# When ScalarE copies the values of a retention slot, and where it cuts the next image

## The diff under test

`read_v` of a slot after the first waits for the projection of that slot instead of its rotation, and `rotate` waits for `read_v`. In ScalarE's order within a slot, `cut_image` goes from the front to behind the copy of the turned queries and keys, which leaves it in front of the square.

```diff
             def read_v(j, t):
-                act.wait_ge(s_rot, at(j, NSLOT, t + 1))
+
+                if t:
+                    act.wait_ge(s_qkv, at(j, NSLOT, t + 1))
+                else:
+                    act.wait_ge(s_rot, at(j, NSLOT, t + 1))
...
             def retention(j):
                 for k in range(NSLOT + 1):
-                    for n, first_slot in enumerate((5, 11)):
-                        if not is_last(j) and 0 <= k - first_slot < WB:
-                            cut_image((j[0], j[1] + 1), n, k - first_slot)
                     if 1 <= k < NSLOT:
                         read_v(j, k)
                     if k >= 1:
...
                         nc.scalar.activation(QKT[:, t % QRING, :, :, :].rearrange("p c a l -> p (c a l)"),
                                              pt[:, :], ACT.Copy).then_inc(s_qkt, 1)
+                    for n, first_slot in enumerate((5, 11)):
+                        if not is_last(j) and 0 <= k - first_slot < WB:
+                            cut_image((j[0], j[1] + 1), n, k - first_slot)
                     if k >= 8 and k % 4 == 0:
                         square(j, 1, k // 4 - 2)
...
             def rotate(j, t):
                 ring = t % 2
                 dve.wait_ge(s_qkv, at(j, NSLOT, t + 1))
+                if t:
+                    dve.wait_ge(s_v, at(j, NSLOT, t + 1))
```

## The computation

```python
x = layernorm(h)
Q = xpos_rope(x @ W_Q); K = xpos_rope(x @ W_K, downscale=True); V = x @ W_V
ret = einsum('bnd,bmd->bnm', Q, K) * D      # D[n, m] = gamma ** (n - m) for n >= m, else 0
h = h + einsum('bnm,bmv->bnv', ret, V)
```

## Baseline

| | |
|---|---|
| median of 3 runs | 684.97 us (684.4 to 685.47) |
| the profiled execution's own time | 681.22 us |
| its span in the profile | 679.4 us |
| TensorE matmul busy | 559.8 us, 82% |
| VectorE busy | 511.9 us, 75% |
| GpSimd busy | 361.3 us, 53% |
| ScalarE busy | 339.3 us, 50% |
| granted TensorE clock, mean | 0.94 |

### Its profile

How to read it: one execution, slowest core, us unless ns; L and a number is a source line. 1 busy time by engine, 2 the same in 40 slices (tenths; PEclk the granted TensorE clock), 3 DMA queues, 4 the chain that set the end, 5 groups by cost and what they waited for, 6 DMA issues and landing times. The chain is left out here.

```text
span 679.4 us, 21481 instructions
## 1 busy us (share of the span) xinstructions
PE 559.8 (82%) x8664; PEld 440.5 (65%) x8664; DVE 511.9 (75%) x1179; ACT 339.3 (50%) x652; POOL 361.3 (53%) x255
## 2 busy tenths in 40 slices
PE   3982379999887989899887989899878998874686
PEld 1662268767766768757766777767666777753565
DVE  1442858967888889966888789966898789877666
ACT  3742324457566724466466734376557622343334
POOL 0001835789327545899127455899039346889000
PEclk9997589999998999999898999999998999977769
DMA  6316201001170511001161411002160410000005
GB/s 198 143 70 127 63 25 65 2 2 50 50 153 23 136 33 66 2 2 60 50 143 64 95 33 64 3 2 70 57 126 2 95 33 3 2 2 1 1 2 124
DMA packets 77669, 38.09 MB, mean 56 GB/s; under 512 B 69382, under 2 KB 76166, under 8 KB 76294
## 3 DMA queue, kind: packets, MB, share of 16 engines
q1 hardware_dynamic: 77314, 36.02, 20.4%
q10 hardware_dynamic: 260, 0.72, 0.3%
HBM read 19.95 MB, written 16.78 MB: 54 GB/s over the span
## 5 line engine op out<-in xcount | busy, mean ns | idle before, releaser
L486 POOL TENSOR_TENSOR st<-st,half 128x16 f32<-128x16 f32 x32 | 96.2, 3009 | 18.3 <-DVE st L780 17.9
L513 POOL TENSOR_TENSOR qk<-terms 128x256 f32<-128x256 f32 x64 | 46.7, 729 | 106.3 <-DVE terms L972 104.9
L715 ACT ACTIVATE terms<-ps,b1t 128x512 f32<-128x512 f32 x128 | 80.6, 682 | 36.8 <-PE ps L1478 36.8
L481 POOL TENSOR_TENSOR xn<-X,st 128x1024 f32<-128x1024 f32 x23 | 43.7, 1900 | 92.1 <-DVE st L773 92.1
L672 ACT ACTIVATE V<-pa 128x256 f32<-128x256 f32 x61 | 23.4, 384 | 130.4 <-DVE terms L972 107.3
L1478 PE MATMUL ps<-xT,w1t 64*128 64x256 f32 x512 | 80.1, 436 | 0.0
L1510 PE MATMUL pa<-w2t,terms 128*64 128x64 f32 x2048 | 77.0, 230 | 0.0
L808 DVE TENSOR_TENSOR taps<-ps,cst 126x320 f32<-126x320 f32 (+1 forms) x104 | 45.6, 479 | 41.1 <-PE ps L1305 40.8
L1510 PEld LDWEIGHTS pa<-w2t,terms 128*64 128x64 f32 x2048 | 74.2, 146 | 0.0
L1344 PE MATMUL pa<-wproj,xT 64*128 64x192 f32 x488 | 56.9, 350 | 20.7 <-ACT V L672 19.0
L970 DVE TENSOR_TENSOR terms<-pa,cos_t 128x512 f32<-128x512 f32 x61 | 42.2, 691 | 21.9 <-PE pa L1344 18.6
(11 more groups left out here) (178 smaller groups left out, 1240.2 us busy)
## 6 DMA issues: line engine op xcount, KB each, us to landing
X<-h_scratch SPq DMA_DIRECT2D x32, 256.0 KB, 4.8
out_dram<-yraw SPq DMA_DIRECT2D x32, 256.0 KB
h_scratch<-strip SPq DMA_DIRECT2D x48, 160.0 KB, 1.8
sq<-in_x_dram SPq DMA_DIRECT2D x7, 1024.0 KB, 5.0
yraw<-in_x_dram SPq DMA_DIRECT2D x1, 1024.0 KB, 7.1
cos_t<-in_position_tables_dram SPq DMA_DIRECT2D x1, 1024.0 KB, 6.1
sin_t<-in_position_tables_dram SPq DMA_DIRECT2D x1, 1024.0 KB, 8.1
cst<-in_small_constants_dram ACTq DMA_DIRECT2D x1, 695.5 KB
```

What stands on the lines that cost most here:

```text
L481: nc.gpsimd.tensor_tensor(quarter(xn, q), quarter(X, q), each_feature(stat(q, 1)), ALU.subtract).then_inc(s_cent, 1)
L486: nc.gpsimd.tensor_tensor(st[:, q, 4, :], st[:, q, 3, :], half[:, 0:2 * CQ], ALU.pow).then_inc(s_rstd, 1)
L513: nc.gpsimd.tensor_tensor(o[:, :, 0, :, :], a[:, :, 0, :, :], b[:, :, 0, :, :], ALU.subtract)
L715: nc.scalar.activation(hid[:, k % 2, h, :, :], ps[:, 2 * (k % 2):2 * (k % 2) + 2, 256 * h:256 * h + 256], ACT.Gelu_apprx_tanh, bias=b1t[:, ...
```

## Timing with the edit

Run time went up by 1.2%.

The changed kernel takes 692.25 us (median of 4 runs, 690.89 to 694.43), the kernel before 684.68 us (4 runs, 681.98 to 685.47). The ratio is 1.0122 with a 95% interval of 1.0087 to 1.0157: slower by 6 to 11 us. The direction was forecast, the size was not: 688.4 us was predicted, and 691.5 us was the top of the range.

The account below looks back on a forecast made before the run. It took retention's serial cycle of rotation, copy and projection as the bound, with VectorE full in layer norm slots. 4 x 0.35 + 6 x 0.55 = 4.7 us, 3.5 counted, gave 688.4 us, range 684.2 to 691.5 us.

Parts of the forecast that it names:

- TensorE's waits are no gain to be had: Retention: the 0.45 us TensorE gains at each wait become a wait of the rotation for the copy; VectorE gains nothing.
- A swapped cycle of the same length, paid for once on entry: Retention, rotation to next rotation: 2.84 us instead of 2.87 us, the copy's 0.43 us paid about once per pair.
- Entry: Start of each pair's retention: the rotation starts later, behind the values copy, counted as 4 x 0.35 us.
- The pieces of the next image: ScalarE, two slots of three pairs: piece (0.67 us) before square (1.06 us) delays values copy and rotation, 6 x 0.55 us.
- Only 3.5 of 4.7 us counted as reaching the end: Whole kernel: of the 4.7 us summed for four pairs' retention, 3.5 us were counted as lengthening the run.
- The strongest way to the other side: Retention: TensorE's order sets the pace, 25 waits give back 0.45 us each, about 674 us; faster by over 0.2%: 0.15.

## Looking back

### Why the prediction had the direction right and the size wrong

**Main cause.** VectorE's rotation (its products with the cosine and sine tables) is on the path that sets the retention's pace, and with ScalarE's copy of the values ahead of it each pair's last rotation starts 1.33 to 1.9 us later after the pair's first: 6.9 us in four pairs, against 7.6 us between the medians (684.68 and 692.25 us). By origin, four pairs together: about 1.9 us because the rotation of slot 1 starts behind the copy (0.47 us each), about 3.0 us because instructions were released later through the order and number of waits in front of them (three times 0.16 to 0.17 us and five times about 0.05 us per pair), about 2.05 us because the copy is held up behind ScalarE's square in two slots (0.28 and 0.37 us in three pairs, 0.10 us in the last).

**TensorE's waits are no gain to be had: right.** The prediction said that the 19 us for which the projection waited for the values copy would come back as a wait of the rotation, because projection, copy and rotation follow one another in either order. The projection's wait is 20.0 us after the change, now for the rotation, and no slot became shorter by more than 0.02 us. In both kernels rotation and copy follow one another; both read the same two PSUM banks. The Trainium skill, PSUM — Partial Sum Buffer, section on bank collisions, says that two engines reading one bank in the same quadrant at once raise an error; nothing here shows it, as it was not tried.

**A swapped cycle of the same length, paid for once on entry: the step that failed.** The prediction added up the way from one rotation to the next in its new order as 0.95, 0.43, 1.36 and about 0.1 us, 2.84 us where it was 2.87 us, and so gave the swap no cost in any slot behind the entry. The cycle measured 3.04 us. Of its four terms the last one was mis-sized: the about 0.1 us from the rotation's end to the next projection was not read from a row, and it was 0.26 us (the copy's 0.43 us were 0.47 us, the other two held to 0.01 us). The delay is not in the way from VectorE to TensorE. With the order of the projection's two waits turned round, so that the one met last stands last, the gap was 0.15 us and the cycle 2.93 us. With the projection's wait for the values and the rotation's wait for the projection left out, both implied by other waits, the cycle was 2.87 us, and the kernel took 688.33 us instead of 692.25 us, 1.0035 (1.0017 to 1.0053) of the kernel before. This cost of about 3 us, in eight slots of each pair, was missing from the sum. The Trainium skill, Perfetto Trace Analysis, section on the per-instruction lifecycle, says that waiting for semaphores and their propagation lie outside the recorded time of an instruction; the trace agrees, the 0.26 us stand in no instruction's duration and must be read from end to start.

**Entry: right, a little small.** For the first rotation of a pair that starts behind a copy, slot 1's, 0.35 us were put into the sum, 0.47 us were measured, 0.42 us with the two implied waits left out.

**The pieces of the next image: the cost is there, but it is the swap's, not that of their new place.** The prediction gave 0.55 us, twice in each of three pairs, to the piece that now stands in front of the square and holds up the copy and the rotation behind it. With the pieces alone moved the kernel took 685.56 us beside 685.5 us, and no rotation of the last three pairs shifted by more than 0.01 us. With the pieces put back and the swap kept it took 693.24 us, and the delay had only gone from slot 9 to slot 13 (0.74 us there). It is the swap that gives the copy an earlier time by which it must be done, so that anything long on ScalarE ahead of it now delays the rotation. In the changed kernel this is 0.28 and 0.37 us, 2.05 us in all instead of 3.3 us.

**Only 3.5 of 4.7 us counted as reaching the end: wrong.** The delay of each slot was handed on to slot 15 without loss: the lateness never fell by more than 0.02 us from one slot to the next. The 4.7 us of the prediction's own terms, 1.4 us on entry and 3.3 us for the pieces, should have stood as they were; with the missing term and the sizes measured they become 6.9 us.

**The strongest way to the other side** was that TensorE's order sets the pace, so that its 19 us of waits are partly won back and the time falls to about 674 us. It did not: in the slots with layer norm work VectorE had no idle time before the rotation, before the change and after it, and every delay of a rotation was handed on.

The 0.7 us between 6.9 us and the medians lie within the spread of the runs (690.89 to 694.43 us). Of the 12.2 us between the two profiles, 5.3 us are not of this pattern. 1.6 us of them stand in the first pair's retention, where TensorE was at its 1.2 GHz level for the first 10 us, and 1.4 us between the first two pairs, where it was at that level once more than in the kernel before; 0.8 us come before the retention and 1.35 us after the last one. The profile of the kernel with the pieces alone moved shows steps of this kind too (1.45 us in its first pair, 1.5 us between its last two, 2.0 us at its end), so they are not the swap's.

### What to carry to other kernels

Where two engines read the same banks one after the other, put the engine that is full first: an idle time of the producer in front of the pair is no gain by itself, the full engine's start is what counts. When an order is swapped, swap the waits with it: write last the wait that is met last, and leave out those that another wait implies; here that was about 3 of 6.9 us. And before a copy is moved ahead of full work, look at the longest instruction that its own engine may be in at that time.

### What was not expected of the hardware

The order of two waits in front of one TensorE instruction was worth 0.11 us each time that the instruction was released by them (0.26 against 0.15 us).

One wait more in front of a VectorE instruction cost about 0.06 us, though it had long been met, where that instruction came straight behind a short one of its own engine. Before, with three waits, the rotation of slot 7 starts 0.06 us ahead of the recorded end of the 0.17 us instruction in front of it; after, with four, it starts at that end:

```profile
260.97 0.17 DVE L773 TENSOR_SCALAR st<-st 128x16 f32<-128x16 f32 x1
261.08 0.69 DVE L970 TENSOR_TENSOR terms<-pa,cos_t 128x512 f32<-128x512 f32 x1
```

```profile
267.34 0.17 DVE L777 TENSOR_SCALAR st<-st 128x16 f32<-128x16 f32 x1
267.51 0.69 DVE L976 TENSOR_TENSOR terms<-pa,cos_t 128x512 f32<-128x512 f32 x1
```

With the rotation's wait for the projection left out, which its wait for the copy implies, the 0.06 us came back: the slot from rotation 6 to 7 took 4.13 us with it, 4.07 us without it. Behind a longer instruction it cost nothing; in slot 2 the rotation with four waits starts 0.07 us ahead of the recorded end of an instruction of 1.10 us:

```profile
249.96 1.10 DVE L1054 TENSOR_TENSOR yraw<-yraw,base 128x512 f32<-128x512 f32 x1
250.99 0.68 DVE L976 TENSOR_TENSOR terms<-pa,cos_t 128x512 f32<-128x512 f32 x1
```

Runs of one and the same kernel differ by some 4 to 7 us, and their granted clocks with them: 681.37 us at 0.940 and 685.36 us at 0.934 for the kernel before, 678.74 us at 0.947 and 685.58 us at 0.934 with the pieces alone moved. A difference of one per cent between two profiles of this kernel has to be taken apart by stage before it is believed.
